# Latent attention: scores made twice, the second time by key and lowered by the row maximum

### What is the reference?

```python
kv_d = lin(x, W_kvD)
q_d = lin(x, W_qD)
...
k = jnp.concatenate([k_c.reshape(B, T, H, hd2), k_r.reshape(B, T, H, hd2)], axis=-1)
q = jnp.concatenate([q_c.reshape(B, T, H, hd2), q_r.reshape(B, T, H, hd2)], axis=-1)
v = v.reshape(B, T, H, DH)
scores = jnp.einsum('bqhd,bkhd->bhqk', q, k) * scale
scores = jnp.where(causal[None, None], scores, -jnp.inf)
probs = jax.nn.softmax(scores, axis=-1)
attn = jnp.einsum('bhqk,bkhd->bqhd', probs, v).reshape(B, T, C)
return lin(attn, W_o)
```

### What was edited?

The scores are made twice for each head. A first pass, two heads ahead, makes them by query into two banks, five fills of up to 512 columns a head, and without the causal blocks; VectorE takes each row's maximum in an instruction that adds a causal strip from a mask in SBUF and writes the masked scores too. The negated maxima, split in a high and a low part, are turned by TensorE (16 columns a head), copied by ScalarE and sent by a DMA into two more rows of the query stack, against which the key stack has ones. The second pass makes the scores by key, already lowered by the maximum, and with causal blocks, in a ring of four banks; ScalarE takes the exponential of a whole bank straight into the operand of the product with the values. There are no transposes of probabilities and no copies of them. The product with the values is made per head and the reciprocal is one instruction of 512 columns. The stacks have three parts of 32 rows in place of four, each staged by one DMA, in three slots; half of the query staging moves to SyncE's queue and the next layer's loads move to GpSimd's. The products that make v come after both halves of the keys and queries.

```diff
...
+    K_PARTS, Q_PARTS = (HIGH, LOW, HIGH), (HIGH, HIGH, LOW)
+    STACK = TILE * len(K_PARTS)
+    SHIFTED = STACK + 2
+    SLOTS, AHEAD, RING, MAX_RING = 3, 2, 4, 2
+    STAGED = 16 * len(K_PARTS)
+    MAX_FILLS = [[(0, 3, 0)], [(0, 2, 0), (0, 0, 3 * P)], [(1, 3, 0)], [(1, 2, 0), (1, 0, 3 * P)], [(0, 1, 0), (1, 1, 2 * P)]]
+    FILLS = [[(0, 0, 0)], [(0, 1, 0), (0, 3, 3 * P)], [(1, 0, 0)], [(1, 1, 0), (1, 3, 3 * P)], [(0, 2, 0), (1, 2, 2 * P)]]
+    NF = len(FILLS)
+    chunk_at = {(b, kt): i * HALF + at for i, fill in enumerate(FILLS) for b, kt, at in fill}
...
+            k_feat = at.sb("k_feat", [P, SLOTS, T], F32R)
+            q_own = at.sb("q_own", [P, SLOTS, PAIR, T], F32R)
...
+            probs_t = at.sb("probs_t", [P, 2, NF * HALF])
...
+            mask = at.sb("mask", [P, SEQ])
+            masked = at.sb("masked", [P, MAX_RING, SEQ])
...
+            def stage_k(eng, p, cols, made):
+                for part, kept in enumerate(K_PARTS):
+                    eng.dma_start(k_feat[part * TILE:(part + 1) * TILE, p % SLOTS, cols].bitcast(F32),
+                                  parts[p * HD:(p + 1) * HD, 0, :, kept, cols].bitcast(F32)).then_inc(made, 16)
+            def stage_q(eng, p, j, cols, made):
+                own = p * HD + j * HD // 2
+                for part, kept in enumerate(Q_PARTS):
+                    to = part * TILE + j * HD
+                    eng.dma_start(q_own[to:to + HD, p % SLOTS, j, cols].bitcast(F32),
+                                  parts[own:own + HD // 2, 1, :, kept, cols].bitcast(F32)).then_inc(made, 16)
...
+                def stage_shift(n):
+                    sp.wait_ge(shift_copied, n + 1)
+                    sp.dma_start(q_own[STACK:SHIFTED, n // PAIR % SLOTS, n % PAIR, :].bitcast(F32),
+                                 shift_rows[:, n % 2, :].bitcast(F32)).then_inc(shift_staged[n % 2], 16)
...
+                for n in range(AHEAD):
+                    stage_shift(n)
+                stage_k(sp, 2, everything, staged[2])
+                stage_q(sp, 2, 0, everything, staged[2])
+                for n in range(HEADS - AHEAD):
+                    stage_shift(n + AHEAD)
+                    p = n // PAIR + SLOTS
+                    if n % PAIR and p < PAIRS:
+                        wait_slot(sp, p)
+                        stage_k(sp, p, everything, staged[p % SLOTS])
+                        stage_q(sp, p, 0, everything, staged[p % SLOTS])
...
+                def max_fill(n, i):
+                    p, j = n // PAIR, n % PAIR
+                    g = n * NF + i
+                    out = bank[RING + g % MAX_RING]
+                    if g >= MAX_RING:
+                        pe.wait_ge(maxed, g - MAX_RING + 1)
...
+                        queries, keys = b * SEQ + qt * P, (qt + 1) * P
+                        last = nc.tensor.matmul(out[:, at_col:at_col + keys], q_own[0:STACK, p % SLOTS, j, queries:queries + P],
+                                                k_feat[0:STACK, p % SLOTS, b * SEQ:b * SEQ + keys], start=True, stop=True)
+                    last.then_inc(max_made, 1)
+                def turn_shift(n):
...
+                    nc.tensor.transpose(bank[7][0:2 * BATCH * QT, 0:P], shift_parts[:, n % 2, :].bitcast(F32), env.ident[:]).then_inc(shift_turned, 1)
+                def score_fill(n, i):
+                    p, j = n // PAIR, n % PAIR
+                    g = n * NF + i
+                    out = bank[g % RING]
+                    if g >= RING:
+                        pe.wait_ge(exped, g - RING + 1)
...
-                    for qt in range(QT):
-                        if n:
-                            pe.wait_ge(exped, (n - 1) * QT + (qt + 1))
-                        nc.tensor.matmul(bank[qt][:, 0:(qt + 1) * P], q_own[:, p % 2, j, b * SEQ + qt * P:b * SEQ + (qt + 1) * P],
-                                         k_feat[:, p % 2, b * SEQ:b * SEQ + (qt + 1) * P], start=True, stop=False)
-                        nc.tensor.matmul(bank[qt][:, qt * P:(qt + 1) * P], env.identb[:], env.causal[:],
-                                         start=False, stop=True).then_inc(scores_made, 1)
...
+                    if i == 0:
+                        pe.wait_ge(shift_staged[n % 2], (n // 2 + 1) * 16)
+                    for b, kt, at_col in FILLS[i]:
+                        keys, queries = b * SEQ + kt * P, SEQ - kt * P
+                        nc.tensor.matmul(out[:, at_col:at_col + queries], k_feat[0:SHIFTED, p % SLOTS, keys:keys + P],
+                                         q_own[0:SHIFTED, p % SLOTS, j, keys:(b + 1) * SEQ], start=True, stop=False)
+                        last = nc.tensor.matmul(out[:, at_col:at_col + P], env.causal[:], env.identb[:], start=False, stop=True)
+                    last.then_inc(scores_made, 1)
...
+                def attend(n):
+                    p, j = n // PAIR, n % PAIR
+                    pe.wait_ge(exped, (n + 1) * NF)
...
                         pe.wait_ge(ctx_read, p)
-                    for j in range(PAIR):
-                        for kt in range(QT):
-                            for b in range(BATCH):
-                                mm = nc.tensor.matmul(bank[6][WIDE * b:WIDE * (b + 1), kt * P:SEQ], v_pad[:, b * QT + kt, PAIR * p + j, :],
-                                                      probs_t[:, probs_slot(p, b, j), packed[kt]:packed[kt] + SEQ - kt * P],
-                                                      start=j + kt == 0, stop=j + kt == PAIR - 1 + QT - 1)
-                    mm.then_inc(ctx_made, 1)
-                scores(0)
...
-                    causal_transposes(nc, env, lambda qt: probs[:, n % 2, qt, :], t_made)
...
+                for i in range(NF):
+                    max_fill(0, i)
+                for i in range(2):
+                    max_fill(1, i)
+                turn_shift(0)
+                for i in range(2, NF):
+                    max_fill(1, i)
+                turn_shift(1)
+                for n in range(HEADS):
+                    for i in range(NF):
+                        score_fill(n, i)
+                        if n + AHEAD < HEADS:
+                            max_fill(n + AHEAD, i)
+                    if n:
+                        attend(n - 1)
+                    if n + AHEAD < HEADS:
+                        turn_shift(n + AHEAD)
+                attend(HEADS - 1)
...
-                        nxt.scale_up(pool, p - 2)
+                    pool.wait_ge(nope_low, 2 * half + 2)
+                    pool.wait_ge(rope_low, 2 * half + 2)
+                    stage_q(pool, 0, 1, half_cols(half), second_staged)
+                for p in range(1, SLOTS):
+                    stage_q(pool, p, 1, everything, pool_staged[p])
+                nxt.load(pool)
+                for p in range(SLOTS, PAIRS):
+                    wait_slot(pool, p)
+                    stage_q(pool, p, 1, everything, pool_staged[p % SLOTS])
+                    if p >= PAIRS - 4:
+                        nxt.scale_up(pool, p - (PAIRS - 4))
...
+                def copy_shift(n):
...
+                    nc.scalar.activation(shift_rows[:, n % 2, :], bank[7][0:2 * BATCH * QT, 0:P], ACT.Copy).then_inc(shift_copied, 1)
...
+                for n in range(HEADS):
+                    if n >= 2:
+                        act.wait_ge(valued, n - 1)
+                    for i in range(NF):
+                        g = n * NF + i
+                        act.wait_ge(scores_made, g + 1)
+                        nc.scalar.activation(probs_t[:, n % 2, i * HALF:(i + 1) * HALF], bank[g % RING], ACT.Exp).then_inc(exped, 1)
+                    if n + AHEAD < HEADS:
+                        copy_shift(n + AHEAD)
...
+                for slot in range(SLOTS):
+                    nc.vector.memset(q_own[:, slot].bitcast(F32), 0.0).then_inc(zeroed, 1)
+                nc.vector.memset(mask[:, 0:SEQ - P], 0.0).then_inc(mask_made, 1)
...
                 dve.wait_ge(table_loaded, 32)
                 for half in range(2):
...
-                def maxima(n):
-                    for qt in range(QT):
-                        dve.wait_ge(scores_made, n * QT + (qt + 1))
-                        nc.vector.tensor_reduce(neg_max[:, n % 2, qt:qt + 1], bank[qt][:, 0:(qt + 1) * P], AX.X, ALU.max,
-                                                negate=True).then_inc(maxed, 1)
...
+                def maxima(n, i):
+                    g, s = n * NF + i, n % 2
+                    source = bank[RING + g % MAX_RING]
+                    dve.wait_ge(max_made, g + 1)
+                    for b, qt, at_col in MAX_FILLS[i]:
+                        keys = (qt + 1) * P
+                        last = nc.vector.tensor_tensor_reduce(masked[:, g % MAX_RING, at_col:at_col + keys], source[:, at_col:at_col + keys], mask[:, SEQ - keys:],
+                                                              1.0, -3e38, ALU.add, ALU.max, row_max[:, s, b * QT + qt:b * QT + qt + 1])
+                    last.then_inc(maxed, 1)
```

(196 more changed lines are left out.)

70 lines of the change are left out of this document (22 added, 48 removed).

### What does the profiler show before the change?

How to read it: one execution, slowest core, us unless ns; L and a number is a source line. 1 busy time by engine, 2 the same in 40 slices (tenths; PEclk the granted TensorE clock), 3 DMA queues, 4 the chain that set the end, 5 groups by cost and what they waited for, 6 DMA issues and landing times. The chain is left out here.

```text
span 1624.8 us, 27445 instructions
## 1 busy us (share of the span) xinstructions
PE 1501.2 (92%) x9589; PEld 1244.6 (77%) x9589; DVE 1059.6 (65%) x2023; ACT 870.4 (54%) x1959; POOL 507.7 (31%) x570
## 2 busy tenths in 40 slices
PE   9799989999999999998788879899999999996987
PEld 7578878788889788887456648678888888875966
DVE  3675456566565554445567764578888888887975
ACT  4433346565565433334466635466666666665734
POOL 0145435254253064453756244011111111101300
PEclk9799999999999999999899979999999999998999
DMA  4321110000001363320465330100000000001000
GB/s 155 105 71 52 52 53 21 20 0 19 0 0 41 113 156 104 93 75 1 89 87 63 37 72 1 56 20 21 10 10 19 19 10 10 19 1 54 2 1 27
DMA packets 70178, 71.51 MB, mean 44 GB/s; under 512 B 26104, under 2 KB 59224, under 8 KB 70096
## 3 DMA queue, kind: packets, MB, share of 16 engines
q1 hardware_dynamic: 64672, 64.73, 14.6%
q0 software_dynamic: 4448, 4.14, 2.3%
q10 hardware_dynamic: 976, 1.57, 0.3%
HBM read 59.77 MB, written 1.21 MB: 38 GB/s over the span
## 5 line engine op out<-in xcount | busy, mean ns | idle before, releaser
L2471 ACT ACTIVATE diff_att_probs<-psum,diff_att_neg_max 128x512 f32<-128x512 f32 x256 | 174.7, 697 | 28.2 <-DVE diff_att_neg_max L2535 28.2
L2535 DVE TENSOR_REDUCE diff_att_neg_max<-psum 128x2 f32<-128x1024 f32 x128 | 153.2, 1218 | 26.4 <-PE psum L2361 26.4
L1447 POOL TENSOR_TENSOR gqa_att_probs<-gqa_att_probs,gqa_att_inv_sum 128x128 f32<-128x128 f32 (+3 forms) x128 | 88.3, 722 | 158.0 <-DVE gqa_att_inv_sum L1581 158.0
L2382 PE MATMUL psum<-x_feat,diff_att_mixed_t 128*128 128x128 f32 x1024 | 125.3, 276 | 0.9 <-ACT diff_att_mixed_t L2477 0.8
L2382 PEld LDWEIGHTS psum<-x_feat,diff_att_mixed_t 128*128 128x128 f32 x1024 | 122.1, 193 | 4.6 <-issue 1.9
L553 POOL TENSOR_TENSOR ahead_w_hi<-ahead_w,ahead_zeros 128x512 fp32r<-128x512 f32 x16 | 16.7, 1041 | 277.4 <-DMA ahead_w<-in_L_attn_Wv 277.3
L1542 ACT ACTIVATE gqa_att_probs<-psum,gqa_att_neg_max 128x128 f32<-128x128 f32 (+3 forms) x128 | 66.5, 526 | 55.2 <-DVE gqa_att_neg_max L1575 55.2
L1068 POOL TENSOR_TENSOR top_scaled<-top_scaled,top_wb 128x512 f32<-128x512 f32 x48 | 65.3, 1366 | 84.6 <-DVE top_scaled L1044 78.6
L2547 DVE SCALAR_TENSOR_TENSOR diff_att_mixed<-diff_att_probs,diff_att_ratio 128x512 f32<-128x512 f32 x128 | 87.7, 748 | 1.1
L1044 DVE TENSOR_TENSOR top_scaled<-top_gate,psum 128x512 f32<-128x512 f32 x48 | 32.9, 687 | 77.5 <-PE psum L101 55.7
L1839 POOL DMA_DIRECT2D mla_att_q_own<-mla_att_parts x136 | 69.3, 518 | 44.8 <-PE psum L1912 44.2
(11 more groups left out here) (482 smaller groups left out, 4880.4 us busy)
## 6 DMA issues: line engine op xcount, KB each, us to landing
top_wb<-top_w_dram SPq DMA_DIRECT2D x16, 384.0 KB, 4.1
golden_wb<-golden_w_dram SPq DMA_DIRECT2D x8, 512.0 KB, 4.6
top_wb<-top_w_dram SPq DMA_DIRECT2D x16, 256.0 KB, 4.2
mla_att_q_own<-mla_att_parts POOLq DMA_DIRECT2D x104, 32.0 KB, 3.8
ahead_w_nat<-in_L_ffn_w SPq DMA_DIRECT2D x16, 192.0 KB, 3.1
ahead_w_nat<-in_L_ffn_v SPq DMA_DIRECT2D x16, 192.0 KB, 4.4
top_down_w<-in_L_ffn_w SPq DMA_DIRECT2D x1, 3072.0 KB, 12.4
mla_att_k_feat<-mla_att_parts SPq DMA_DIRECT2D x48, 64.0 KB, 5.5
```

The costliest lines, as they stand in the source:

```text
L1447: last = nc.gpsimd.tensor_tensor(tile, tile, inv_sum[:, s, qt:qt + 1].to_broadcast([P, (qt + 1) * P]), ALU.mult)
L2382: last = nc.tensor.matmul(bank[6][:, qt * P:(qt + 1) * P], mixed_t[:, u % 2, kt, qt * P:(qt + 1) * P], v_tok[:, head, b * QT + kt, :], sta ...
L2471: last = nc.scalar.activation(probs[:, qt, m, :], bank[2 * (qt % 2) + m], ACT.Exp, bias=neg_max[:, qt, m:m + 1], accum_out=row_sum[:, qt, ...
L2535: nc.vector.tensor_reduce(neg_max[:, qt, :], psum[:, 2 * (qt % 2):2 * (qt % 2) + 2, :], AX.X, ALU.max, negate=True).then_inc(maxed, 1)
```

### How fast was the old version?

| What | Value |
|---|---|
| time, median of 3 | 1629.24 us (1626.26 to 1629.35) |
| span of the profiled execution (its own time is not listed apart from the three) | 1624.8 us |
| busy share of the span: TensorE matmul, weight load | 92%, 77% |
| VectorE, ScalarE, GpSimd | 65%, 54%, 31% |
| the layer's loop | about 791 to 943 us |
| TensorE busy in 920 to 942 us, and in 942 to 955 us | 16.89 of 22, 7.13 of 13 us |

### What was expected?

VectorE was taken to decide the attention loop: first scores at about 808 us, two heads 13, six pairs 101, the end 17, so about 939 against 943. The forecast was 1624 us, range 1604 to 1644.

### What happened to the run time?

The edit cost 0.98% of the run time.

The changed kernel takes 1646.31 us (median of four, 1640.24 to 1648.84) against 1628.72 us: 1.0098 times the time before, 95% interval 1.0075 to 1.0121, so about 17 us slower. Run again beside later experiments it took 1645.52 us, 1.0112 times (1.009 to 1.0135).

A forecast was written before the change was run, and what follows sets the result against it.

The forecast's parts named there:

- TensorE's own work: Attention loop: about 13 us a pair, hardly less than before, as a second score pass replaces the transposes.
- The maximum with two operands: VectorE's row maximum in the attention loop, priced like the two-operand context product: estimated 4.2 us a head.
- The feared half rate: Two-operand maximum at half the assumed rate: VectorE needs 4 us more in each of 16 heads, about 1660 us.
- The reciprocal of 512 columns: One VectorE instruction after the second of five fills, about 3.5 us; TensorE stalls behind it with two first-pass banks.
- 10.2 us for a head with a reciprocal, 6.6 for one without, 16.8 a pair: Attention loop, VectorE deciding: the counted time of each kind of head and of a pair.
- the six pairs: Attention loop after the first two heads: six pairs of heads were put at 101 us.
- The first scores: Loop start: scores usable at about 808 us, after staging both halves, two heads of maxima and the shift's DMA.
- Fewer staging transfers: Loop start: they gain time there, which the reciprocal's stall gives back; no separate size given.
- The two heads after that: Attention loop, directly after the first usable scores: two heads were put at 13 us.
- The end: Last part of the attention loop, after the six pairs: put at 17 us.
- The forecast end of 939 us: Loop end, summed from first scores, two heads, six pairs and the end: about 939 us, against 943 before.

### Why was the prediction wrong?

The forecast was 1624 us, no clear move, with a range of 1604 to 1644; measured were 1646.3, slower.

The main cause of the measured outcome: once in every pair of heads, VectorE's reciprocal (3.35 us) and two context products (0.68 us each) hold up both a bank of the first pass and the only bank of the product with the values. TensorE stands still for 2.8 and then 1.5 to 1.8 us, and the granted clock falls to the lower of its two levels (0.50, that is 1.2 GHz, from the end of the first wait to the end of the second), so that the product takes 3.6 to 4.5 us in place of 2.4. A pair takes 18.9 us, where the pairs before took 17.0. With the reciprocal replaced by a copy alone the kernel took 1611.4 us, 34 less and faster than before. With TensorE merely kept busy in its waits, by products that nobody reads, it took 1630.8, with a second bank for the product 1627.4; either alone brings a pair to 16.9 or 17.0 us, the layer to 182.5 or 181.3 (183.3 before) and the kernel back to about the time before. Both together were not run.

Point by point:

- TensorE's own work was put at about 13 us a pair, hardly less than before, since a second pass of scores replaces the transposes. About 1 us too high: with the waits filled, a pair of 16.9 us holds 4.5 us of thrown-away products and half a microsecond of waits, which leaves 11.9. Before, TensorE was busy 87.4 us of 100, so 14.9 a pair: by busy time the change saved 3 us a pair there, where the prediction saw hardly any saving.
- The maximum with two operands was put at 4.2 us a head. Right: 57.9 us of maxima and 10.7 us of instructions that read their results out, over 16 heads, are 4.3. The feared half rate did not occur (679 ns for 512 columns).
- The reciprocal of 512 columns was put at 3.5 us and said to stop TensorE behind the second fill. Right: 3.35 us and a wait of 2.83 us. The second wait, of 1.5 to 1.8 us ahead of the product with the values, for its only bank, it did not name; with a second bank for the product that wait went, and a pair fell by 1.9 us.
- "10.2 us for a head with a reciprocal, 6.6 for one without, 16.8 a pair": this is the step that failed. Measured were 12.3 to 13.2 and 6.0 to 6.1, 18.9 a pair. With the clock held up by the useless products they were 10.9 and 6.0, so 16.9, and the price of the waits in clock, 2.0 us a pair, was left out. That 16.8 and 16.9 agree so well is luck: one head was put 0.7 us too low and the other 0.6 too high, and the prediction does not say what its 10.2 and 6.6 are added up from. Its TensorE durations had been taken from rows at a granted clock of 0.98. Over the six pairs the miss is 11.7 us (112.7 for 101).
- The first scores were put at 808 us. They came at 816.6, in an execution whose layer began 3.1 us later, so 5.5 us late, for TensorE had to wait 7.4 us for the transfer of the shift rows. With the next layer's loads moved behind the fourth pair's staging this wait was gone and the scores came 7.7 us sooner in the layer, but the layer became only 1.0 us shorter: the loads now held up the shift rows of a later head by 3.8 us, and that head took 4.9 us longer. Fewer staging transfers were said to gain at the start. The start did not gain: between 791 and 816 us the DMA engines were busy 0.84 of the time, before 0.70.
- The two heads after that were put at 13 us and took 18.8, at a granted clock of 0.53. The wait ahead of them is not why: with the loads moved it was gone, and they took 19.0 us at 0.51. What keeps the clock low there stays open. The end was put at 17 us and took 20.3. With the two points above this makes up the 26.3 us between the forecast end of 939 and the measured one (968.4 less the 3.1).
- The forecast end of 939 us was set against 943 us. That was a slip on the other side: 943 lies within the old kernel's last product, and its last context product ended at 952.8. By its own numbers the forecast should have been about 10 us lower still, at about 1614, so the error of the mechanism is larger than that of the time, and it is luck that the forecast missed by no more.

About 5 of the 17 us lie outside the layer, if the profiled executions stand for the others, and remain unexplained.

The granted clock was 0.50 in 810 to 830 us, which begins in the wait for the shift rows, 0.59 from the end of a pair's first wait to the end of its slow product, 1.00 in the busy stretch after it, and 1.00 from 838 to 938 us once the waits were filled. The Trainium skill ("TensorE: Matmul & The Clock Gate", Part 1, "What's actually happening") says that the throttled state is the default and activity releases it; these rows agree.

### What carries over to other kernels?

When a change lets one engine stop TensorE once a round, price the wait twice: its own length and the work after it at the lower of the two clock levels, by rows taken at that level. Before counting an engine's busy share, list what it must finish between two uses of the same bank: VectorE was busy 66 us of 100 here and still set the pace, and a second bank was worth as much as the whole loss (1627.4 us against 1646.3, and 1628.7 before). Cutting the long instruction into four parts did not help here (1642.9 us), since the wait moved to the next place that needs the same work done.

### What did the runs show of the hardware?

- In these traces the same idle time cost clock in few long pieces and hardly any in many short ones. Before, TensorE was idle 12.6 us of 100 with waits of at most 0.7 us, and the granted clock was 0.98. With the reciprocal replaced by a copy it was idle 12.1 us of 100, most of it in waits of 1.8 us, and the clock was 0.86. Not every such wait cost clock: behind one of six the product took 2.37 us at 1.00, and no run shows why that one.
- Products that nobody reads paid for themselves here: about 4.5 us of them a pair, nearly all inside waits, made the changed kernel 15 us faster.
- VectorE's reciprocal costs by columns: 512 in one instruction took 3354 ns, four of 128 took 941 ns each, and a copy of the same 512 took 687 ns. The Trainium skill ("VectorE: DVE Perf Modes", "First, the fixed hardware budget") calls it an iterative divide with a repeat count of 8; here the ratio to the copy is 4.9.
